# Last graph's output by column halves, a graph-by-graph first product, one small term on another engine, and a new order of steps

### What is the reference?

```python
for l in range(2):
    m_left, m_right = h @ W_left[l].T, h @ W_right[l].T
    u = where(j >= i, h @ m_left.T, h @ m_right.T) / sqrt(384)
    att = exp(u) * adj; att = att / (att.sum(-1) + 1e-10)
    ctx = att @ (h @ W_lin[l].T + b_lin[l])
    h = relu((ctx - mean) / (std(ddof=1) + 1e-3) * a + b)
x = layernorm(x + h)
q, k, v = x @ Wq.T, x @ Wk.T, x @ Wv.T + bv       # 12 heads of 32
a = q @ k.T * 384**-0.5 + adj
o = (softmax(a) @ v) @ Wo.T + bo
out = layernorm(x + o)
```

### What does the change do?

For the last graph in the list, graph 7, the steps `y`, `add`, `bn_out`, `result` and `store` are each split in two, by columns 0 to 191 and 192 to 383, with the right half first up to the statistics; each half's statistics go into one buffer and are aggregated together. The first product of all, graph 0's and 1's `m0_0`, takes its first side one graph after the other (128 columns for each) in the order in which the inputs are ready, and the second side for both at once. The term `spread` of a layer's normalization, which multiplies 1e-3 by the attention's row sum, is made by ScalarE as a step `eps` and no longer by VectorE. Two waits for an earlier graph's use of the same statistics buffers are written out. The TIMETABLE is a new order of all steps; of it the head and the end are shown.

```diff
-1:load_xT 1:x_hi 0:load_w0 0:load_xT 0:load_w1 0:w_hi0 0:x_hi 0:w_lo0 0:load_w2 1:first_x_lo 2:load_xT 0:w_hi1 3:load_xT
-0:load_w3 0:w_hi2 0:first_x_lo 2:x_hi 3:x_hi 0:load_w7 0:w_hi3 0:w_lo1 0:m0_0 2:x_lo 0:w_lo2 0:m_hi0_0 3:x_lo 0:load_w4
-0:m0_1 0:w_lo3 2:m0_0 3:load_adj 1:load_adj 0:load_w6 2:m_hi0_0 0:m_lo0_0 0:m0_2 2:m0_1 0:m_hi0_1 0:m_hi0_2 0:w_hi4
...
-7:pT2 5:o_hi 4:var_out 6:y 7:v_bias 5:o_lo 3:result 2:result 7:p_copy1 7:p_copy2 7:oT 5:y 6:add 4:root_out 4:result
-4:store 7:o_hi 6:bn_out 7:o_lo 6:aggr_out 2:store 6:var_out 5:add 7:y 5:bn_out 3:store 6:root_out 6:result 6:store
-5:aggr_out 7:add 5:var_out 7:bn_out 7:aggr_out 7:var_out 5:root_out 7:root_out 5:result 5:store 7:result 7:store
+1:load_xT 1:x_hi 0:load_w0 0:load_xT 0:w_hi0 0:w_lo0 2:load_xT 0:load_w1 3:load_xT 1:first_x_lo 0:x_hi 0:load_w2
+0:first_x_lo 2:load_adj 2:x_hi 0:w_hi1 2:x_lo 0:load_w3 3:x_hi 0:w_lo1 0:load_w4 0:w_hi2 0:w_hi3 0:w_lo2 3:x_lo
+0:load_adj 0:masks 0:m0_0 0:w_lo3 2:m0_0 2:m_hi0_0 0:w_hi4 0:load_w5 1:load_adj 2:m0_1 0:edge_bias 0:m_hi0_0 0:w_hi5
+0:load_lin0_rows 2:m_lo0_0 1:masks 3:load_adj 0:w_lo4 0:m0_1 0:m_lo0_0 0:m_hi0_1 0:m0_2 0:load_w6 1:lin0 0:m_lo0_1
...
+6:add 6:bn_out 2:store 6:aggr_out 6:var_out 6:root_out 1:store 7:o_lo 5:add 7:y1 7:y0 3:store 6:result 5:bn_out 7:add1
+5:aggr_out 7:add0 5:var_out 7:bn_out1 7:bn_out0 6:store 5:root_out 7:aggr_out 7:var_out 7:root_out 4:store 5:result
+7:result0 7:result1 5:store 7:store0 7:store1
...
+    **{f"y{k}": [f"y{k}"] for k in range(HALVES)},
...
+            def store_half(n, k):
+
+                sp.wait_ge(result_ready.sem, result_ready.at(n, f"result{k}"))
+                sp.dma_start(out[n][:, half(k)], x1_of(n)[:, half(k)]).then_inc(half_stored, 16)
...
+            def first_m(n):
+
+                bank_free(n, "m0_0")
+                to = bank(n, "m0_0").rearrange("p (g s n) -> p s g n", g=PAIR, s=2)
+                w = [w_sides[h][:, 0, 0, :].rearrange("p (s t n) -> p s t n", s=2, t=HC) for h in (HI, LO)]
+                weight_split(n, SIDES[0][0][0])
+                for g in sorted(both(n), key=lambda g: x_hi_ready.at(g, "x_hi")):
+                    act_split(0, g)
+                    split_product(to[:, 1, g, :], lambda h, t: w[h][:, 0, t, :], halves_of(actT, g))
+                weight_split(n, SIDES[0][0][1])
+                split_product(to[:, 0], lambda h, t: w[h][:, 1, t, :],
+                              lambda h, t: actT[h][pair_set(n)][:, t]).then_inc(filled.sem, 1)
+
             def m(n, l, c):
+                if (n, l, c) == (0, 0, 0):
+                    first_m(n)
+                    return
                 act_split(l, *both(n))
...
+            def y_half(n, k):
+
+                pe.wait_ge(act_took.sem, act_took.at(n, "oT"))
+                pe.wait_ge(dve_took.sem, dve_took.at(n, "oT"))
+                bank_free(n, f"y{k}")
+                columns = H // HALVES
+                split_product(bank(n, f"y{k}", 0, columns), lambda h, t: oT[h][n % SETS][:, t, :],
+                              lambda h, t: w_full[h][:, O, t * H + k * columns:t * H + (k + 1) * columns])\
+                    .then_inc(filled.sem, 1)
...
+            def eps(n, l):
+                s = n % SETS
+                if l == 0 and n >= SETS:
+
+                    act.wait_ge(own.sem, own.at(n - SETS, "spread1"))
+                if l == 1:
+
+                    act.wait_ge(own.sem, own.at(n, "spread0"))
+                act.wait_ge(consts_ready, 1)
+                act.wait_ge(dve_took.sem, dve_took.at(n, f"ctx{l}"))
+                act.activation(eps_term[s][:, :], bank(n, f"ctx{l}", H, H + 1), ACT.Identity, bias=least_eps[:, :],
+                               scale=1e-3).then_inc(eps_ready.sem, 1)
...
-                dve.bn_stats(bn[FIRST][s][:, :], bank(n, f"ctx{l}", 0, H)).then_inc(own.sem, 1)
-                dve.tensor_scalar(eps_term[s][:, :], bank(n, f"ctx{l}", H, H + 1), 1e-3, W_SCALE * 1e-3 * 1e-10,
-                                  ALU.mult, ALU.add).then_inc(dve_took.sem, 1)
+                dve.bn_stats(bn[FIRST][s][:, :], bank(n, f"ctx{l}", 0, H)).then_inc(dve_took.sem, 1)
 
             def aggregate(n, k, name):
 
-                dve.wait_ge(own.sem, own.at(n, f"bn_{name}"))
+                halved = n == LAST_GRAPH and name == "out"
+                if name in ("ctx0", "ctx1"):
+                    dve.wait_ge(dve_took.sem, dve_took.at(n, name))
+                else:
+                    dve.wait_ge(own.sem, own.latest(*((n, f"bn_out{k}") for k in range(HALVES))) if halved
+                                else own.at(n, f"bn_{name}"))
                 if name == "ctx0" and n >= SETS:
 
                     dve.wait_ge(x1_ready.sem, x1_ready.at(n - SETS, "x1"))
-                dve.bn_aggr(moments[k][n % SETS][:, :], bn[k][n % SETS][:, :]).then_inc(aggr_ready.sem, 1)
+                if name == "out" and n >= SETS:
+
+                    dve.wait_ge(result_ready.sem, result_ready.at(n - SETS, "result"))
+                stats = bn_halves if halved else bn[k][n % SETS]
+                dve.bn_aggr(moments[k][n % SETS][:, :], stats[:, :]).then_inc(aggr_ready.sem, 1)
...
-                dve.wait_ge(dve_took.sem, dve_took.at(n, f"ctx{l}"))
+                dve.wait_ge(eps_ready.sem, eps_ready.at(n, f"eps{l}"))
...
+            def add_half(n, k):
+
+                dve.wait_ge(residual_ready.sem, residual_ready.at(n, "residual"))
+                dve.wait_ge(filled.sem, filled.at(n, f"y{k}"))
+                dve.scalar_tensor_tensor(out=x1_of(n)[:, half(k)], in0=bank(n, f"y{k}", 0, H // HALVES),
+                                         scalar=1.0 / W_SCALE, in1=x1_of(n)[:, half(k)], op0=ALU.mult, op1=ALU.add)\
+                   .then_inc(dve_took.sem, 1)
+
+            def out_stats_half(n, k):
+
+                dve.wait_ge(dve_took.sem, dve_took.at(n, f"y{k}"))
+                dve.bn_stats(bn_halves[:, 6 * k:6 * (k + 1)], x1_of(n)[:, half(k)]).then_inc(own.sem, 1)
+
+            def result_half(n, k):
+
+                s = n % SETS
+
+                dve.wait_ge(root_ready.sem, root_ready.at(n, "out"))
+                dve.tensor_scalar(x1_of(n)[:, half(k)], x1_of(n)[:, half(k)], moments[LAST][s][:, 0:1],
+                                  ln_scale[LAST][s][:, :], ALU.subtract, ALU.mult).then_inc(result_ready.sem, 1)
+
             def out_stats(n):
 
+                if n >= SETS:
+
+                    dve.wait_ge(aggr_ready.sem, aggr_ready.at(n - SETS, "out"))
```

More of the change, by code:

```diff
@@ L39 @@
 TIMETABLE = """
-1:load_xT 1:x_hi 0:load_w0 0:load_xT 0:load_w1 0:w_hi0 0:x_hi 0:w_lo0 0:load_w2 1:first_x_lo 2:load_xT 0:w_hi1 3:load_xT
-0:load_w3 0:w_hi2 0:first_x_lo 2:x_hi 3:x_hi 0:load_w7 0:w_hi3 0:w_lo1 0:m0_0 2:x_lo 0:w_lo2 0:m_hi0_0 3:x_lo 0:load_w4
-0:m0_1 0:w_lo3 2:m0_0 3:load_adj 1:load_adj 0:load_w6 2:m_hi0_0 0:m_lo0_0 0:m0_2 2:m0_1 0:m_hi0_1 0:m_hi0_2 0:w_hi4
-0:m_lo0_1 0:m_lo0_2 2:m_lo0_0 1:masks 0:load_adj 2:m_hi0_1 3:masks 0:u0 1:u0 0:load_w5 0:masks 0:w_lo4 2:m0_2 2:m_lo0_1
-1:mask0 1:side0 1:lin0 0:lin0 0:load_lin0_rows 1:exp0 2:m_hi0_2 0:mask0 2:load_adj 0:load_w8 1:att0 2:m_lo0_2
@@ L45 @@
[L45 to L94, removed]
@@ L95 @@
-6:live 7:probs1 6:prob_scale 3:o_lo 6:v_bias 6:p_scale0 5:v 6:p_scale1 7:min 3:y 0:result 6:p_scale2 6:pT0 7:probs2
-3:add 7:inverse 6:pT1 7:live 5:pT0 7:prob_scale 5:v_bias 6:p_copy0 6:pT2 6:p_copy1 3:bn_out 6:p_copy2 0:store 4:add
-3:aggr_out 7:p_scale0 2:bn_out 5:pT1 1:result 2:aggr_out 5:p_copy0 2:var_out 5:pT2 6:oT 7:pT0 7:p_scale1 5:p_copy1
-3:var_out 4:bn_out 7:p_scale2 5:p_copy2 6:o_hi 4:aggr_out 3:root_out 6:o_lo 1:store 7:pT1 7:p_copy0 2:root_out 5:oT
-7:pT2 5:o_hi 4:var_out 6:y 7:v_bias 5:o_lo 3:result 2:result 7:p_copy1 7:p_copy2 7:oT 5:y 6:add 4:root_out 4:result
@@ new lines @@
+0:load_lin0_rows 2:m_lo0_0 1:masks 3:load_adj 0:w_lo4 0:m0_1 0:m_lo0_0 0:m_hi0_1 0:m0_2 0:load_w6 1:lin0 0:m_lo0_1
+0:m_hi0_2 0:m_lo0_2 1:u0 0:u0 0:load_w7 2:m_hi0_1 0:load_w8 3:masks 2:m0_2 1:mask0 2:edge_bias 0:w_hi6 0:mask0
+1:lin_bias0 0:lin0 2:masks 0:side0 1:side0 1:exp0 2:m_hi0_2 0:exp0 1:att0 2:m_lo0_1 0:w_lo6 1:ctx0 2:m_lo0_2 0:att0
+0:lin_bias0 1:bn_ctx0 0:load_rows 1:eps0 0:ctx0 1:aggr_ctx0 0:bn_ctx0 0:eps0 1:root_ctx0 0:w_hi8 2:u0 0:aggr_ctx0 3:u0
+1:spread0 3:lin0 2:mask0 0:root_ctx0 1:scale0 1:shift_ctx0 0:spread0 0:scale0 0:load_w10 3:mask0 1:norm0 0:load_w9
@@ new lines @@
+0:shift_ctx0 2:side0 1:zT 3:side0 2:exp0 0:norm0 3:exp0 0:load_w11 1:relu 1:h_hi 0:zT 3:lin_bias0 0:relu 3:att0 0:w_lo8
+2:lin0 0:h_hi 2:att0 3:ctx0 1:h_lo 2:lin_bias0 2:ctx0 0:h_lo 0:w_lo5 2:bn_ctx0 0:load_w13 2:aggr_ctx0 2:root_ctx0
+3:bn_ctx0 2:eps0 3:eps0 0:load_w12 2:spread0 2:scale0 3:aggr_ctx0 1:lin1 2:shift_ctx0 3:root_ctx0 3:spread0 0:w_hi7
+3:scale0 3:shift_ctx0 0:m1_0 0:lin1 2:load_x 3:norm0 3:zT 2:norm0 0:m1_1 0:w_lo7 0:m_hi1_0 3:relu 3:h_hi 0:m_lo1_0
+4:load_xT 0:m_hi1_1 2:zT 0:m_lo1_1 2:relu 0:m1_2 3:edge_bias 3:h_lo 0:m_hi1_2 3:lin1 0:m_lo1_2 2:h_hi 1:u1 0:load_x
@@ new lines @@
```

(55 more changed lines are left out.)

22 lines of the change are left out of this document (16 added, 6 removed).

### What did one profiled run look like?

The page is one execution under the profiler, slowest core; times in us unless marked ns, Lnnn a source line. Parts: engine busy times, 40 slices in busy tenths (PEclk is TensorE's granted clock), DMA queues, the critical chain, the costliest instruction groups (busy, mean ns, idle before and its releaser), DMA issues.

```text
span 192.5 us, 5896 instructions; the slowest of 8 cores (191.0 to 192.5 us)
## 1 busy us (share of the span) xinstructions
PE 179.9 (93%) x2144; PEld 136.2 (71%) x2144; DVE 146.3 (76%) x512; ACT 121.3 (63%) x363; POOL 107.9 (56%) x154
## 2 busy tenths in 40 slices
...
GB/s 121 266 287 345 324 158 3 41 169 205 70 113 3 0 81 99 3 0 87 3 0 0 3 0 7 0 3 0 3 0 5 2 3 0 3 0 43 44 126 123
...
## 3 DMA queue, kind: packets, MB, share of 16 engines
...
## 4 chain that ended last, share of the span: by engine, by line
PE 77%; DVE 13%; DMA 3%; issue 2%; SPq 1%; ACT 0%; POOLq 0%; POOL 0%; DVEq 0%
PE psum L438 52%; PE psum L516 6%; PE psum L505 6%; PE psum L569 5%; DVE scores_or_probsT L882 5%; DMA probs<-weights_dram 3%; PE psum L446 3%; PE psum L558 3%; PE psum L583 2%; PE psum L499 1%; DVE z L862 1%; DVE input_or_hT L847 1%; DVE qkT L751 1%; DVE minus_min L892 1%; DVE minus_max L882 1%
## 5 line engine op out<-in xcount | busy, mean ns | idle before, releaser
L438 PE MATMUL psum<-actT_hi,w_sides_hi 128*128 128x256 f16 x144 | 39.6, 275 | 1.7 <-DVE w_sides_lo L735 1.3
L438 PE MATMUL psum<-actT_hi,w_sides_lo 128*128 128x256 f16 x144 | 39.6, 275 | 0.0
L438 PE MATMUL psum<-actT_lo,w_sides_hi 128*128 128x256 f16 x144 | 39.6, 275 | 0.0
L685 ACT ACTIVATE probs<-scores_or_probsT,minus_max 128x128 f32<-128x128 f32 x96 | 37.1, 390 | 0.5 <-DVE minus_max L882 0.5
L1033 POOL TENSOR_TENSOR probs<-probs,prob_scale 128x512 f32<-128x512 f32 x24 | 25.2, 1072 | 11.2 <-DVE prob_scale L915 11.2
L617 ACT ACTIVATE sidesT_hi<-psum 128x512 f16<-128x512 f32 x24 | 14.1, 592 | 18.4 <-PE psum L438 18.3
L882 DVE CUSTOM_DVE_ANT_0 scores_or_probsT<-psum,edge_bias 128x128 f32<-128x128 f32 x96 | 21.8, 283 | 3.7 <-PE psum L558 3.7
L751 DVE TENSOR_TENSOR sidesT_lo<-psum,sidesT_hi 128x512 f16<-128x512 f32 x24 | 16.0, 682 | 11.3 <-ACT sidesT_hi L617 11.3
L438 PE MATMUL psum<-x1T_hi,w_sides_hi 128*128 128x256 f16 x72 | 19.6, 273 | 0.0
L438 PE MATMUL psum<-x1T_lo,w_sides_hi 128*128 128x256 f16 x72 | 19.6, 273 | 0.0
L438 PE MATMUL psum<-x1T_hi,w_sides_lo 128*128 128x256 f16 x72 | 19.6, 273 | 0.0
...
## 6 DMA issues: line engine op xcount, KB each, us to landing
...
```

The source lines that it names most:

```text
L438: last = pe.matmul(to, lhs(lh, t), rhs(rh, t), start=(t == 0 and k == 0), stop=(t == HC - 1 and k == 2))
L685: last = act.activation(probs[s][:, h, :], scores_or_probsT[s][:, h, :], ACT.Exp, bias=minus_max[s][:, h:h + 1], scale=-1.0, accum_out=row ...
```

### How long did it take before?

| | before |
|---|---|
| median of 3 runs | 193.24 us (192.43 to 193.63) |
| profiled execution, its own time | 194.25 us |
| its span on the slowest core | 192.5 us (cores 191.0 to 192.5) |
| TensorE busy | 179.9 us (93%) |
| VectorE busy | 146.3 us (76%) |
| ScalarE busy | 121.3 us (63%) |
| GpSimd busy | 107.9 us (56%) |
| TensorE's share of the chain that ended last | 77% |

### What did the forecast say?

The prediction took TensorE to bound the kernel, busy for 179.9 us of a 192.5 us span. It summed 193.24 - 1.0 (head) - 0.3 (middle) - 0.4 (tail) = 191.5 us, with a range of 189.8 to 193.4 us.

### Faster or slower?

Change in run time: -0.61%.

The changed kernel takes 191.92 us (median of 20 runs, 191.55 to 196.18) against 193.52 us for the kernel before in the same 20 rounds; the ratio is 0.9939 with a 95% interval of 0.9916 to 0.9961. It is faster, by 0.4 to 0.8%. Some executions, six of these 20 of before and one of after among them, were disturbed and took up to 221 us; the ratios leave them out, so the gain is rather the 1.2 us of the ratio (0.8 to 1.6 us) than the 1.6 us between the medians.

What follows compares the result with a forecast made beforehand.

Steps and rivals of the forecast that it cites:

- the head: Start of the kernel: the new order fills TensorE's 1.25 us wait for the third weight part; about 1.0 us back.
- the middle: From 100 to 150 us: taking a one-column operation per layer and graph off VectorE and reordering saves 0.3 us.
- the tail: Behind the last product: with halves, half of the addition and statistics runs under the products; 0.4 us saved.
- The way to the other side: Mid-kernel: TensorE waits for busier VectorE and ScalarE, about four more 0.9 us waits, some 195.2 us; chance of slower 0.09.

### Why was the prediction right in size, and where its terms failed?

The main cause of the measured gain (193.52 to 191.92 us by the medians; ratio 0.9939, which is 1.2 us) is the new head of the order. With the new head alone in the old kernel the time was 192.75 us beside 193.50 us (ratio 0.9947, 0.9908 to 0.9986). With the old head put back into the changed kernel it was above that of before (1.0087, 1.0052 to 1.0122).

In the profiles the head's gain lies in two places. By the end of the first five weight products some 0.38 us are won: the second pair's first products run while the third weight part is still loading and being split. With only the old order of these products put back the ratio was 1.0118 (1.0042 to 1.0194): the product that needs the third part then waits 1.27 to 2.62 us for it, and on seven of eight cores TensorE's granted clock falls to 0.50 for a while. The other 0.50 us are won near 35 us, where layer 1 of the first pair begins. There the old head lets VectorE split a weight part just ahead of a GpSimd operation of the attention, which takes 1.22 us, and TensorE waits for GpSimd twice, 0.26 and 0.25 us. The new head does that split 6 us earlier, the GpSimd operation takes 0.46 us, and both waits are gone. This gain stays when the old order of the first products is put back; that the place of the split brings it is read from the traces, and no run moves the split alone.

The prediction was 191.5 us with a range of 189.8 to 193.4 us, as 193.24 less 1.0 us for the head, 0.3 us for the middle and 0.4 us for the tail. The measured 0.6% lies within 1%, to which it gave a chance of 0.47. That the size came out near is in part luck: 1.7 us were forecast and 1.2 us measured, and more than half of the head's share came from a place that the prediction did not look at, while the middle and the tail brought some 0.1 us together.

- That TensorE bounds the kernel held: it is busy 93% of the span before and after.
- The head was priced at 1.0 us out of a wait of 1.25 us for the third weight part. Alone it brought 0.75 us by the medians and 1.0 us by the ratio (0.3 to 1.8 us), so its size can't be told from the forecast. The wait did go, but not for nothing: the second part now loads behind one more input, and TensorE waits for it on seven of eight cores, 1.02 us on the slowest core. By the end of the first five products only 0.38 us were won (19.29 to 18.91 us, mean of the cores at full clock). The step that failed is to look for the whole gain in that wait: the larger part, 0.50 us, came near 35 us.
- The first product graph by graph, counted as part of the head, brought nothing that shows: with it joint again the ratio was 0.9929 (0.9893 to 0.9965). Its early start ends in the wait for the second weight part.
- The middle was priced at 0.3 us; it brought none. Behind the first five products the old rest takes 164.04 us to the last product and the new one 164.09 us, both after the new head. The wait for score maxima fell from 2.7 to 0.6 us, and four others, 1.7 us in sum, came. These rows would still leave 0.4 us; the stretch as a whole shows nothing of it. The step that failed is to count a wait that a new order shortens as time won. The prediction also set the 2.7 us beside the 1.86 us that TensorE idles from 100 to 150 us, but they are of the whole run: only two of the four waits, 1.5 us, lie in that stretch.
- The tail was priced at 0.4 us; from the start of the last product to the end it is 7.09 us before and 7.00 us after, and with the end whole again 7.12 us: 0.1 us. The step that failed is that a half of the addition and statistics would run under the products. VectorE was in another graph's statistics from 184.00 us on, which the list puts ahead, so the first half's addition began at 184.47 us, beside the last matmul. The halves also take longer than the whole did: the two additions 0.67 us for 0.52 us, the two results 0.67 us for 0.48 us.
- The way to the other side, new waits in the middle, came in part: they are there, but no larger in sum than those that went.

The two profiles alone would have told another story: their spans differ by 2.5 us, and the one of before has a stretch at a granted clock of 0.81 that the one after lacks. With all weights zero that stretch was absent in the old order too, and its time was not below that of before (1.0038, 0.9995 to 1.0081). So the clock is not what the runs measured.

What stays open: why the old head with the new rest is slower than before. Its trace shows where it loses: on core 4 TensorE falls back by 0.7 us against the changed kernel between 31 and 32.2 us, with two waits for ScalarE of 0.13 and 0.22 us, and hardly more behind them. The stretch behind the first five products takes 164.99 us instead of the 164.54 us of the old order, and one core ran for 3.4 us at half clock besides. Which step does it, no run isolates. And the runs bound what the rest of the change brings, but don't resolve it: 0.9947 and 0.9939 have intervals 0.5 to 0.8% wide.
